# Expert stages of a hybrid transformer block: VectorE operations merged per chunk of tokens, and one step moved behind the positions

## The chip, the cores and the metric

The kernel runs on one core of a Trainium2 chip. The time is that of one execution on the device, in microseconds; the kernel before was run three times, and one more execution was taken with the hardware profiler. A core has a matrix engine (TensorE, PE in the rows), VectorE (DVE), ScalarE (ACT), GpSimd (POOL) and SyncE (SP), each with its own instruction queue. They meet only at semaphores.

## What is computed

Four residual layers on x of shape 4 x 512 x 256 (2048 tokens): a polynomial attention, a mixture of experts, a softmax attention, and the same mixture of experts again. The change touches only the mixture, which is called twice:

```
logits = flat @ router_w.T                         # 2048 x 32
scores = sqrt(softplus(logits))
_, idx = top_k(scores + expert_bias, 4)            # four experts of 32 for each token
topv   = take_along_axis(scores, idx); topv = topv / (topv.sum(-1) + 1e-20)
out    = sum over the four of  topv * (silu(clip(x@wg.T)) * clip(x@wu.T)) @ wd.T
out    = out + the same with one shared expert that every token uses
x      = x + out
```

## The kernel before

The tokens lie as 16 tiles of 128 rows. An expert stage (its tensors are named mix_a in the first call, mix_b in the second) has three parts.

**Routing.** The tiles are taken in four chunks of four. For each chunk TensorE turns the tiles (L1678) and forms the logits (L234); ScalarE copies them (L243), takes the absolute value (L245) and the exponential (L247); VectorE adds one and keeps the rounding (one_more, L254 and L256); ScalarE takes the logarithm (L265); VectorE completes the softplus (L273, L274); ScalarE takes the root (L281). VectorE then picks the top four (L289 to L298), compares the 32 expert numbers with them (the one-hot, hot, L302: one operation for each of the four tiles, 128 elements each) and sums to a mask (L305). TensorE turns the masks into ranks with seven small matmuls (L313 to L319), which its queue holds until ScalarE's L245 of the next chunk is done, and ScalarE copies the ranks out (take_ranks, L328), behind L247 of the next chunk. VectorE's positions (L338 to L347) adds ranks to counts, multiplies by hot (prod, L342: again four operations), sums over the experts (L344) and writes posi. GpSimd then sends each of the chunk's 16 pieces (4 tiles x 4 experts) with an indirect DMA into the table "dispatched" (send, L370): 64 in the stage, in one queue. The shared expert's matmuls and its VectorE work (L1898 to L1912) are spread over the rounds of the same loop, two and three rounds behind.

**Pairs.** When all 64 sends have landed, SyncE loads blocks of 128 rows, two at a time, 48 pairs. TensorE turns a pair (L1550), multiplies by gate and up weights (L1560), turns the hidden values of the pair two steps back (L1578) and multiplies by the down weights (L1569); VectorE clips and gates between (L1614 to L1662), ScalarE copies (L1586 to L1607), GpSimd stores the result rows (L1670). At steps 8, 14, 20 and 26 of this loop VectorE also computes the routing weights of one chunk (weights, L354 to L361), between its work of that step and that of the next; its first operation is the same product by tile, four times.

**Gathering back.** The four results of each token are loaded and added, scaled by the weights (L1970).

What sets the order: VectorE runs one queue in the order in which the loops are written. The routing loop has seven rounds b, and in each: softplus(b), top_experts(b), one_more(b+1), positions(b), then the norm of chunk b+2 and the shared expert's work. ScalarE's queue in round b is logarithm(b), root(b), the copies and exponent(b+1), take_ranks(b), deviation(b+2), which waits for VectorE's norm of chunk b+2, and the shared expert's sigmoid.

Of the kernel before, what the change touches and what calls it, by code (L numbers as in the profile page):

```python
# [16 lines left out]
ALU = mybir.AluOpType  # L17
# [3 lines left out]
P = 128  # L21
D = 256
NB, T = 4, 512
# [6 lines left out]
E, I, K = 32, 128, 4  # L30
# [84 lines left out]
class Routing:  # L115
# [168 lines left out]
    def top_experts(self, v, q):  # L284

        t, n = self.chunks[q]
        v.wait_ge(self.score_ready, q + 1)
        b4 = self.bias[:, :].rearrange("p (o e) -> p o e", o=1).broadcast_to((P, n, E))
        self.then(v, v.tensor_tensor(self.biased[:, 0:n, :], self.score[:, t:t + n, :], b4, ALU.add))  # L289
        v.memset(self.pad[:, :], 0.0)  # L290
        for j in range(n):
            last = v.max(self.top[:, j, :], self.biased[:, j, :])
        self.then(v, last)
        v.memset(self.pad[:, :], 0.0)
        for j in range(n):
            last = v.max_index(self.topi[:, j, :], self.top[:, j, :], self.biased[:, j, :])
        self.then(v, last)
        self.then(v, v.tensor_copy(self.topf[:, 0:n, :], self.topi[:, 0:n, 0:K]))  # L298
        for j in range(n):
            it = self.iota_e.rearrange("p (o e) -> p o e", o=1).broadcast_to((P, K, E))  # L300
            tk = self.topf[:, j, :].rearrange("p (k o) -> p k o", o=1).broadcast_to((P, K, E))
            last = v.tensor_tensor(self.hot[:, t + j], it, tk, ALU.is_equal)  # L302
        self.then(v, last)
        with self.nc.allow_low_precision(reason="zeros and ones, exact in bf16"):
            v.tensor_reduce(self.mask[:, 0:n, :], self.hot[:, t:t + n, :, :].rearrange("p t k e -> p t e k"), AX.X, ALU.add  # L305
                            ).then_inc(self.mask_ready, 1)
# [23 lines left out]
    def positions(self, v, q):  # L330

        t, n = self.chunks[q]
        hot = self.hot[:, t:t + n]
        prod, place, posf = (a[:, 0:n] for a in (self.prod, self.place, self.posf))
        v.wait_ge(self.rank_ready, q + 1)
        v.wait_ge(self.mask_ready, q + 1)
        c4 = self.place0[:, :].rearrange("p (o e) -> p o e", o=1).broadcast_to((P, n, E))
        self.then(v, v.tensor_tensor(self.place0[:, :], self.base[:, :], self.count[:, :], ALU.add))  # L338
        self.then(v, v.tensor_tensor(place, self.rank[:, E:(n + 1) * E].rearrange("p (t e) -> p t e", e=E), c4, ALU.add))
        self.then(v, v.tensor_tensor(self.count[:, :], self.count[:, :], self.rank[:, 0:E], ALU.add))  # L340
        for j in range(n):
            last = v.tensor_tensor(prod[:, j], hot[:, j], place[:, j:j + 1, :].broadcast_to((P, K, E)), ALU.mult)  # L342
        self.then(v, last)
        self.then(v, v.tensor_reduce(posf, prod, AX.X, ALU.add))  # L344
        v.tensor_copy(self.rows[:, t:t + n, D:D + K], self.topf[:, 0:n, :])
        v.tensor_copy(self.rows[:, t:t + n, D + K:ROW], self.res_c[:, t:t + n, :])
        v.tensor_copy(self.posi[:, t:t + n, :], posf).then_inc(self.pos_ready, 1)  # L347

    def weights(self, v, q):

        t, n = self.chunks[q]
        picked, total = self.picked[:, 0:n, :], self.total[:, 0:n]
        for j in range(n):
            last = v.tensor_tensor(self.prod[:, j], self.hot[:, t + j], self.score[:, t + j:t + j + 1, :].broadcast_to((P, K, E)),  # L354
                                   ALU.mult)
        self.then(v, last)
        self.then(v, v.tensor_reduce(picked, self.prod[:, 0:n], AX.X, ALU.add))  # L357
        self.then(v, v.tensor_reduce(total, picked, AX.X, ALU.add))
        self.then(v, v.tensor_scalar(total, total, 1e-20, None, ALU.add))
        self.then(v, v.reciprocal(total, total))  # L360
        self.then(v, v.tensor_tensor(self.weight[:, t:t + n, :], picked,  # L361
                                     total.rearrange("p (t o) -> p t o", o=1).broadcast_to((P, n, K)), ALU.mult))
# [1079 lines left out]
def experts(nc, sb, xs_d, y_d, down_d, tag):  # L1442
# [15 lines left out]
    with ExitStack() as ctx:  # L1458
# [7 lines left out]
        r = Routing(nc, ctx, sb, xs_d, tag)  # L1466
# [366 lines left out]
        def _(v):  # L1833
            v.wait_ge(set_up, 2)

            def norm(q):

                t, n = r.chunks[q]
                for k in range(t, t + n):
                    r.tile_stats(v, k)  # L1840
                r.variance(v, q)
                r.invert(v, q)
                for k in range(t, t + n):
                    r.standardise(v, k)
# [3 lines left out]
            def then(ins):  # L1848
                ins.then_inc(planned, 1)
                v.wait_ge(planned, chain.next())  # L1850

            def make_plan():

                v.wait_ge(r.done, r.own.n)
                n3 = count[:, :].rearrange("p (e o) -> p e o", o=1).broadcast_to((P, E, 16))
                s3 = steps.rearrange("p (o s) -> p o s", o=1).broadcast_to((P, E, 16))
                then(v.tensor_tensor(many[:, :, :], n3, s3, ALU.is_gt))
                then(v.tensor_reduce(tiles_e[:, :], many[:, :, :], AX.X, ALU.add))
                then(v.tensor_tensor_scan(ends[:, :], one_e[:, :], tiles_e[:, :], 0.0, ALU.mult, ALU.add))
                then(v.tensor_tensor(starts[:, :], ends[:, :], tiles_e[:, :], ALU.subtract))  # L1860

                then(v.tensor_scalar(hot_e[:, :], ends[:, :], iota_p, None, ALU.is_le))
                then(v.tensor_reduce(meta[:, 0:1], hot_e[:, :], AX.X, ALU.add))
                then(v.scalar_tensor_tensor(out=hot_e[:, :], in0=iota_e, scalar=meta[:, 0:1], in1=starts[:, :],
                                            op0=ALU.is_equal, op1=ALU.mult))
                then(v.tensor_reduce(meta[:, 1:2], hot_e[:, :], AX.X, ALU.add))
                then(v.scalar_tensor_tensor(out=hot_e[:, :], in0=iota_e, scalar=meta[:, 0:1], in1=count[:, :],
                                            op0=ALU.is_equal, op1=ALU.mult))
                then(v.tensor_reduce(meta[:, 7:8], hot_e[:, :], AX.X, ALU.add))
                then(v.tensor_tensor(meta[:, 2:3], iota_p, meta[:, 1:2], ALU.subtract))  # L1870
                then(v.tensor_scalar(meta[:, 2:3], meta[:, 2:3], float(SLOT), None, ALU.mult))
                then(v.tensor_tensor(meta[:, 7:8], meta[:, 7:8], meta[:, 2:3], ALU.subtract))
                then(v.scalar_tensor_tensor(out=meta[:, 3:4], in0=meta[:, 0:1], scalar=float(REG), in1=meta[:, 2:3],
                                            op0=ALU.mult, op1=ALU.add))
                then(v.tensor_scalar(meta[:, 4:5], meta[:, 0:1], float(E), None, ALU.is_lt))
                then(v.tensor_tensor(meta[:, 5:6], meta[:, 3:4], meta[:, 4:5], ALU.mult))
                then(v.tensor_scalar(meta[:, 6:7], meta[:, 0:1], float(E - 1), None, ALU.min))
                v.tensor_scalar(diag[:, :], ident, meta[:, 0:1], None, ALU.mult)
                v.tensor_scalar(diag_n[:, :], ident, meta[:, 7:8], None, ALU.mult).then_inc(meta_ready, 1)
# [27 lines left out]
            def shared_add(b):  # L1907

                for j in range(TJ):
                    n = TJ * b + j  # L1910
                    v.wait_ge(y_psum, n + 1)
                    v.tensor_tensor(X[:, n, :], X[:, n, :], p_y[j % 2], ALU.add).then_inc(x_added, 1)  # L1912
# [6 lines left out]
            for b in range(ROUNDS):  # L1919
                if b < NB:  # L1920
                    r.softplus(v, b)
                    r.top_experts(v, b)
                if b + 1 < NB:
                    r.one_more(v, b + 1)
                if b < NB:
                    r.positions(v, b)
                if b == PLAN - 1:
                    make_plan()
                if b + 2 < NB:
                    norm(b + 2)  # L1930
                if b == PLAN:
                    take_plan()
                if 0 <= b - L_HID < NB:
                    shared_hidden(b - L_HID)
                if 0 <= b - L_ADD < NB:
                    shared_add(b - L_ADD)
# [20 lines left out]
            with v.Fori(0, NT // BACK) as g:  # L1957
                for pair in range(BACK // 2):
                    before = (K - 1) * (BACK * g + 2 * pair)
                    for k in range(K):  # L1960
                        for i in range(2):
                            q = 2 * pair + i
                            n = BACK * g + q
# [87 lines left out]
```

## Time and profile before

| | value |
|---|---|
| runs | 1382.08, 1390.45, 1395.98 us; median 1390.45 us |
| profiled execution | 1387.36 us, its span 1385.7 us |
| PE busy | 1015.9 us, 73% of the span |
| VectorE busy | 760.3 us, 55%, 2422 instructions |
| ScalarE busy | 571.9 us, 41% |
| GpSimd busy | 434.7 us, 31% |
| mean granted clock of TensorE | 0.834 of full speed |

The profile is one execution. Busy shares are averages over stages with different limits; a matmul's end is modelled, so a busy PE is not a PE at its peak. In the page's slices the two expert stages are plain to see: GpSimd's digits rise in both, and the DMA throughput falls to 100 to 150 GB/s. The spans used below are, in us from the span's start: routing 324 to 436 and 1046 to 1158, pairs 440 to 610 and 1162 to 1332.

### The profile page before, as it was taken

The page shows a single profiled execution, that of the slowest core. Times are in us where ns is not written, and L with a number is a line of the kernel's source. Part 1 is how long each engine was busy: PE and PEld are TensorE (multiplying, and loading weights), DVE is VectorE, ACT ScalarE, POOL GpSimd, SP SyncE. Part 2 cuts the span into 40 slices and gives each one's busy share as a digit, 9 for nine tenths or more (in the row PEclk, how much of TensorE's full clock was granted, in tenths as well). Part 3 has the DMA queues.
Part 4 walks back from the last instruction along what each step waited for, and adds up shares of the span by engine and source line. Part 5 has one row for each costly group of instructions (what it writes and reads, how often), then busy time and mean ns, then how long its engine had stood idle before and what let it go on. Part 6 is the DMA issues. An engine that isn't in the chain of part 4 may idle for free. (4 is left out here: it accounts for less than half of the span.)

```text
span 1385.7 us, 22989 instructions
## 1 busy us (share of the span) xinstructions
PE 1015.9 (73%) x6816; PEld 694.6 (50%) x6816; DVE 760.3 (55%) x2422; ACT 571.9 (41%) x1061; POOL 434.7 (31%) x469
## 2 busy tenths in 40 slices
PE   4798988895456998980568969879694556989960
PEld 2444554453323887870344635546353324878850
DVE  4656465634663665657682453723715663666647
ACT  2465555672520444440316517247064411444430
POOL 1313122310674454660401102002000773555650
PEclk8788889895577999995788989979896578999985
DMA  9999970003223444426000000000003223444426
GB/s 363 414 413 414 414 337 1 1 1 127 86 102 102 129 127 123 146 61 244 30 1 4 2 4 2 0 3 0 3 2 127 102 106 99 134 124 128 148 79 258
DMA packets 71540, 171.88 MB, mean 124 GB/s; under 512 B 12066, under 2 KB 41714, under 8 KB 70908
## 3 DMA queue, kind: packets, MB, share of 16 engines
q1 hardware_dynamic: 56072, 136.43, 27.0%
q0 software_dynamic: 15360, 34.13, 7.0%
q8 instruction: 54, 0.88, 0.3%
q14 instruction: 54, 0.44, 0.1%
HBM read 64.91 MB, written 113.97 MB: 129 GB/s over the span
## 5 line engine op out<-in xcount | busy, mean ns | idle before, releaser
L1670 POOL DMA_INDIRECT results<-rows_mix_b_sb,toi_mix_b_sb x96 | 94.5, 984 | 93.5 <-ACT rows_mix_b_sb L1607 74.9
L1670 POOL DMA_INDIRECT results<-rows_mix_a_sb,toi_mix_a_sb x96 | 94.0, 979 | 95.0 <-ACT rows_mix_a_sb L1607 76.3
L546 ACT ACTIVATE s_a_sb<-ps 128x1024 f32<-128x1024 f32 x96 | 84.4, 881 | 91.1 <-PE ps L719 91.1
L719 PE MATMUL ps<-qT_a_sb,kT_a_sb 32*128 32x256 f32 (+1 forms) x768 | 108.0, 405 | 9.0 <-ACT kT_a_sb L598 5.4
L1180 ACT ACTIVATE pr_b_sb<-ps 128x1024 f32<-128x1024 f32 x96 | 84.1, 881 | 63.6 <-PE ps L1300 51.3
L868 DVE TENSOR_TENSOR pr_a_sb<-s_a_sb 128x1024 f32<-128x1024 f32 x64 | 61.6, 962 | 84.6 <-POOL s_a_sb L509 79.6
L509 POOL TENSOR_SCALAR_AFFINE_SELECT s_a_sb<-s_a_sb 128x512 f32<-128x512 f32 x64 | 49.5, 774 | 168.7 <-ACT s_a_sb L546 168.4
L1560 PE MATMUL ps<-Wgu_sb,xT_mix_a_sb 128*128 x384 | 96.8, 398 | 0.0
L1560 PE MATMUL ps<-Wgu_sb,xT_mix_b_sb 128*128 x384 | 96.1, 396 | 0.0
L1399 DVE TENSOR_REDUCE nm_b_sb<-ps 128x2 f32<-128x256 f32 (+3 forms) x128 | 94.1, 813 | 1.1 <-PE ps L1275 1.1
L719 PEld LDWEIGHTS ps<-qT_a_sb,kT_a_sb 32*128 32x128 f32 x768 | 68.1, 206 | 49.5 <-issue 36.4
L1099 POOL TENSOR_TENSOR qk_b_sb<-qk_b_sb,stk_b_sb 128x512 f32<-128x512 f32 x16 | 18.6, 1162 | 223.5 <-ACT stk_b_sb L1151 223.4
L1297 PE MATMUL ps<-st_b_sb 99*128 99x256 bf16 (+1 forms) x384 | 70.0, 277 | 22.1 <-issue 10.9
L370 POOL DMA_INDIRECT dispatched<-rows_mix_a_sb,posi_mix_a_sb x64 | 63.1, 986 | 47.2 <-DVE posi_mix_a_sb L347 28.0
L1560 PEld LDWEIGHTS ps<-Wgu_sb,xT_mix_a_sb 128*128 128x128 f32 x384 | 73.2, 201 | 8.8
L1273 PE MATMUL ps<-st_b_sb 96*128 96x128 bf16 (+3 forms) x256 | 62.6, 304 | 20.3 <-DVE nm_b_sb L1399 14.1
L370 POOL DMA_INDIRECT dispatched<-rows_mix_b_sb,posi_mix_b_sb x64 | 62.4, 974 | 47.1 <-DVE posi_mix_b_sb L347 27.9
L1560 PEld LDWEIGHTS ps<-Wgu_sb,xT_mix_b_sb 128*128 128x128 f32 x384 | 72.6, 199 | 8.7
L1614 DVE TENSOR_SCALAR gu_mix_a_sb<-ps 128x512 f32<-128x512 f32 x48 | 33.2, 691 | 63.9 <-PE ps L1560 63.9
L1614 DVE TENSOR_SCALAR gu_mix_b_sb<-ps 128x512 f32<-128x512 f32 x48 | 33.2, 691 | 62.6 <-PE ps L1560 62.6
L1297 PEld LDWEIGHTS ps<-st_b_sb 99*128 99x128 bf16 x384 | 38.2, 104 | 50.0 <-issue 32.7
L734 PE MATMUL ps<-pr_a_sb,Vs_a_sb 128*32 128x256 f32 (+1 forms) x768 | 60.3, 390 | 2.3 <-DVE z_a_sb L880 1.8
(364 smaller groups left out, 2340.1 us busy)
## 6 DMA issues: line engine op xcount, KB each, us to landing
dispatched<-wqkv_a_sb SPq DMA_DIRECT2D x4, 16896.0 KB, 95.0
xs_mix_a_sb<-dispatched SPq DMA_DIRECT2D x96, 132.0 KB
xs_mix_b_sb<-dispatched SPq DMA_DIRECT2D x96, 132.0 KB
Wgu_sb<-gate_up SPq DMA_DIRECT2D x1, 8448.0 KB, 78.4
Wd_mix_a_sb<-down SPq DMA_DIRECT2D x1, 4224.0 KB, 13.7
Wd_mix_b_sb<-down SPq DMA_DIRECT2D x1, 4224.0 KB
xT_all_mix_a_sb<-results SPq DMA_DIRECT2D x8, 512.0 KB, 6.7
rows_mix_a_sb<-results SPq DMA_DIRECT2D x8, 512.0 KB, 7.2
```

The source lines that it names most:

```text
L370: pool.indirect_dma_start(self.xs_d, bass.IndirectOffsetOnAxis(ap=self.posi[:, t, k:k + 1], axis=0), self.rows[:, t, :], None).then_inc(se ...
L546: act.activation(s2[:, u % 3, :, 0:w], scores[u % 2][:, :, 0:w], ACT.Square).then_inc(s_read, 1)
L719: mm = pe.matmul(scores[u % 2][:, i, 0:w], kT[r:r + 32, b % 2, chunk, i % 2, mt * P:(mt + 1) * P], qT[r:r + 32, b % 2, chunk, qc * 256 + o ...
L734: mm = pe.matmul(oacc[c % 2][32 * i:32 * i + 32, off:off + w], Vs[:, b % 2, mt, 4 * g + i, :], pr[:, u % 3, i, 0:w], start=(mt == 0), stop ...
L868: v.tensor_tensor(pr[:, u % 3, :, 0:w], s, s, ALU.mult).then_inc(pD_ready, 1)
L1180: act.activation(pr[:, (u - 1) % 3, :, 0:w], src, ACT.Exp).then_inc(p_ready, 1)
L1273: pe.matmul(ps[:, bank, 0:(j + 1) * P], st[0:KS, 0, h, j * P:(j + 1) * P], st[0:KS, 1, h, 0:(j + 1) * P], start=True, stop=False)
L1297: mm = pe.matmul(scores[(u - 1) % 2][:, i, 0:w], st[0:KR, 1, h, mt * P:(mt + 1) * P], st[0:KR, 0, h, qc * 256 + off:qc * 256 + off + w], s ...
L1399: v.tensor_reduce(nm[:, j, 2 * hp:2 * hp + 2], ps[:, bank:bank + 2, 0:(j + 1) * P], AX.X, ALU.max, negate=True).then_inc(m_read, 1)
L1560: mm = pe.matmul(p_gu[p % 2][:, i, :], xT[:, p % 2, i, c, :], up[i][c], start=(c == 0), stop=(c == 1))
L1614: v.tensor_scalar(gu[:, p % 2], p_gu[p % 2], CLIP, -CLIP, ALU.min, ALU.max).then_inc(t_clip, 1)
L1670: pool.indirect_dma_start(y_d, CLS(ap=toi[:, p % RING, i:i + 1], axis=0), ys[:, p % RING, i, :], None, bounds_check=NRES - 1, oob_is_err=F ...
```

## The change

Three kinds of edit, all in the expert stage. The four operations by tile become one operation over the chunk in three places: hot in top_experts, prod in positions, prod in weights; each computes the same 512 elements for every partition. In the routing loop one_more(b+1) is issued behind positions(b) (in round 3 there is no one_more, and the plan's steps stay behind the positions). The shared expert stays where it was, two and three rounds behind.

```diff
--- before.py
+++ after.py
@@ -296,11 +296,9 @@
             last = v.max_index(self.topi[:, j, :], self.top[:, j, :], self.biased[:, j, :])
         self.then(v, last)
         self.then(v, v.tensor_copy(self.topf[:, 0:n, :], self.topi[:, 0:n, 0:K]))
-        for j in range(n):
-            it = self.iota_e.rearrange("p (o e) -> p o e", o=1).broadcast_to((P, K, E))
-            tk = self.topf[:, j, :].rearrange("p (k o) -> p k o", o=1).broadcast_to((P, K, E))
-            last = v.tensor_tensor(self.hot[:, t + j], it, tk, ALU.is_equal)
-        self.then(v, last)
+        it = self.iota_e.rearrange("p (o e) -> p o e", o=1).broadcast_to((P, n * K, E))
+        tk = self.topf[:, 0:n, :].rearrange("p t (k o) -> p (t k) o", o=1).broadcast_to((P, n * K, E))
+        self.then(v, v.tensor_tensor(self.hot[:, t:t + n].rearrange("p t k e -> p (t k) e"), it, tk, ALU.is_equal))
         with self.nc.allow_low_precision(reason="zeros and ones, exact in bf16"):
             v.tensor_reduce(self.mask[:, 0:n, :], self.hot[:, t:t + n, :, :].rearrange("p t k e -> p t e k"), AX.X, ALU.add
                             ).then_inc(self.mask_ready, 1)
@@ -338,9 +336,8 @@
         self.then(v, v.tensor_tensor(self.place0[:, :], self.base[:, :], self.count[:, :], ALU.add))
         self.then(v, v.tensor_tensor(place, self.rank[:, E:(n + 1) * E].rearrange("p (t e) -> p t e", e=E), c4, ALU.add))
         self.then(v, v.tensor_tensor(self.count[:, :], self.count[:, :], self.rank[:, 0:E], ALU.add))
-        for j in range(n):
-            last = v.tensor_tensor(prod[:, j], hot[:, j], place[:, j:j + 1, :].broadcast_to((P, K, E)), ALU.mult)
-        self.then(v, last)
+        p4 = place.rearrange("p t (k e) -> p t k e", k=1).broadcast_to((P, n, K, E))
+        self.then(v, v.tensor_tensor(prod, hot, p4, ALU.mult))
         self.then(v, v.tensor_reduce(posf, prod, AX.X, ALU.add))
         v.tensor_copy(self.rows[:, t:t + n, D:D + K], self.topf[:, 0:n, :])
         v.tensor_copy(self.rows[:, t:t + n, D + K:ROW], self.res_c[:, t:t + n, :])
@@ -350,10 +347,8 @@
 
         t, n = self.chunks[q]
         picked, total = self.picked[:, 0:n, :], self.total[:, 0:n]
-        for j in range(n):
-            last = v.tensor_tensor(self.prod[:, j], self.hot[:, t + j], self.score[:, t + j:t + j + 1, :].broadcast_to((P, K, E)),
-                                   ALU.mult)
-        self.then(v, last)
+        s4 = self.score[:, t:t + n, :].rearrange("p t (k e) -> p t k e", k=1).broadcast_to((P, n, K, E))
+        self.then(v, v.tensor_tensor(self.prod[:, 0:n], self.hot[:, t:t + n], s4, ALU.mult))
         self.then(v, v.tensor_reduce(picked, self.prod[:, 0:n], AX.X, ALU.add))
         self.then(v, v.tensor_reduce(total, picked, AX.X, ALU.add))
         self.then(v, v.tensor_scalar(total, total, 1e-20, None, ALU.add))
@@ -1920,12 +1915,11 @@
                 if b < NB:
                     r.softplus(v, b)
                     r.top_experts(v, b)
-                if b + 1 < NB:
-                    r.one_more(v, b + 1)
-                if b < NB:
                     r.positions(v, b)
                 if b == PLAN - 1:
                     make_plan()
+                if b + 1 < NB:
+                    r.one_more(v, b + 1)
                 if b + 2 < NB:
                     norm(b + 2)
                 if b == PLAN:
```

VectorE's queue in round 0 of the first expert stage, from the one-hot on; hot, prod and mask are as above, place the position table, posf and posi the positions, plus and ex what one_more writes. Before:

```order
L302 TENSOR_TENSOR hot_mix_a_sb<-const_sb,topf_mix_a_sb 128x128 x4
L305 TENSOR_REDUCE mask_mix_a_sb<-hot_mix_a_sb 128x128
L254 TENSOR_SCALAR plus_mix_a_sb<-ex_mix_a_sb 128x128
L256 SCALAR_TENSOR_TENSOR ex_mix_a_sb<-plus_mix_a_sb,ex_mix_a_sb 128x128
L338 TENSOR_TENSOR place_mix_a_sb<-base_mix_a_sb,count_mix_a_sb 128x32
L339 TENSOR_TENSOR place_mix_a_sb<-rank_mix_a_sb,place_mix_a_sb 128x128
L340 TENSOR_TENSOR count_mix_a_sb<-count_mix_a_sb,rank_mix_a_sb 128x32
L342 TENSOR_TENSOR prod_mix_a_sb<-hot_mix_a_sb,place_mix_a_sb 128x128 x4
L344 TENSOR_REDUCE posf_mix_a_sb<-prod_mix_a_sb 128x16
L345 COPY rows_mix_a_sb<-topf_mix_a_sb 128x4x4
L346 COPY rows_mix_a_sb<-const_sb 128x4x4
L347 CAST posi_mix_a_sb<-posf_mix_a_sb 128x16
```

The same place after the change:

```order
L301 TENSOR_TENSOR hot_mix_a_sb<-const_sb,topf_mix_a_sb 128x512
L303 TENSOR_REDUCE mask_mix_a_sb<-hot_mix_a_sb 128x128
L336 TENSOR_TENSOR place_mix_a_sb<-base_mix_a_sb,count_mix_a_sb 128x32
L337 TENSOR_TENSOR place_mix_a_sb<-rank_mix_a_sb,place_mix_a_sb 128x128
L338 TENSOR_TENSOR count_mix_a_sb<-count_mix_a_sb,rank_mix_a_sb 128x32
L340 TENSOR_TENSOR prod_mix_a_sb<-hot_mix_a_sb,place_mix_a_sb 128x512
L341 TENSOR_REDUCE posf_mix_a_sb<-prod_mix_a_sb 128x16
L342 COPY rows_mix_a_sb<-topf_mix_a_sb 128x4x4
L343 COPY rows_mix_a_sb<-const_sb 128x4x4
L344 CAST posi_mix_a_sb<-posf_mix_a_sb 128x16
L254 TENSOR_SCALAR plus_mix_a_sb<-ex_mix_a_sb 128x128
L256 SCALAR_TENSOR_TENSOR ex_mix_a_sb<-plus_mix_a_sb,ex_mix_a_sb 128x128
```

The two rows of one_more (L254, L256) have moved from ahead of the positions to behind them, and each group of four operations on 128 elements is one on 512.

VectorE's queue in the pair loop, behind step 8 of the first expert stage, where the weights of chunk 0 are computed; gu, sg and h are the gated hidden values. Before:

```order
L354 TENSOR_TENSOR prod_mix_a_sb<-hot_mix_a_sb,score_mix_a_sb 128x128 x4
L357 TENSOR_REDUCE picked_mix_a_sb<-prod_mix_a_sb 128x16
L358 TENSOR_REDUCE total_mix_a_sb<-picked_mix_a_sb 128x4
L359 TENSOR_SCALAR total_mix_a_sb<-total_mix_a_sb 128x4
L360 RECIPROCAL total_mix_a_sb<-total_mix_a_sb 128x4
L361 TENSOR_TENSOR weight_mix_a_sb<-picked_mix_a_sb,total_mix_a_sb 128x16
L1619 TENSOR_TENSOR sg_mix_a_sb<-sg_mix_a_sb,gu_mix_a_sb 128x256
L1634 TENSOR_TENSOR to_mix_a_sb<-xs_mix_a_sb,tile_e_mix_a_sb 128x8
L1626 TENSOR_TENSOR h_mix_a_sb<-sg_mix_a_sb,gu_mix_a_sb 128x256
```

The same place after the change:

```order
L351 TENSOR_TENSOR prod_mix_a_sb<-hot_mix_a_sb,score_mix_a_sb 128x512
L352 TENSOR_REDUCE picked_mix_a_sb<-prod_mix_a_sb 128x16
L353 TENSOR_REDUCE total_mix_a_sb<-picked_mix_a_sb 128x4
L354 TENSOR_SCALAR total_mix_a_sb<-total_mix_a_sb 128x4
L355 RECIPROCAL total_mix_a_sb<-total_mix_a_sb 128x4
L356 TENSOR_TENSOR weight_mix_a_sb<-picked_mix_a_sb,total_mix_a_sb 128x16
L1614 TENSOR_TENSOR sg_mix_a_sb<-sg_mix_a_sb,gu_mix_a_sb 128x256
L1629 TENSOR_TENSOR to_mix_a_sb<-xs_mix_a_sb,tile_e_mix_a_sb 128x8
L1621 TENSOR_TENSOR h_mix_a_sb<-sg_mix_a_sb,gu_mix_a_sb 128x256
```

Nothing is moved here; the first row is one operation in place of four, and the gate (sg) and hidden (h) products of the next step follow it in the queue as before.

## Rows read from the trace of the kernel before

**Rows 1.** Chain of waits, second expert stage: start us, us, what.

```profile
1071.77 0.91 DVE prod_mix_b_sb L342 x4
1072.70 0.70 DVE posf_mix_b_sb L344
...
1074.61 1.05 POOL dispatched L370
...
1153.95 0.96 POOL dispatched L370
```

**Rows 2.** Groups of GpSimd: count, then busy us, mean ns, idle before, releasers.

```profile
L370 POOL DMA_INDIRECT dispatched<-rows_mix_a_sb,posi_mix_a_sb x64 | 63.1, 986 | 47.2 <-DVE posi_mix_a_sb L347 28.0 <-issue 19.2
L370 POOL DMA_INDIRECT dispatched<-rows_mix_b_sb,posi_mix_b_sb x64 | 62.4, 974 | 47.1 <-DVE posi_mix_b_sb L347 27.9 <-issue 19.2
```

**Rows 3.** Timeline, round 0 of the second stage: start us, us, engine, line, operation.

```profile
1066.27 1.02 DVE L305 TENSOR_REDUCE mask_mix_b_sb<-hot_mix_b_sb 128x128 bf16<-128x512 f32 x1
...
1068.94 0.29 PE L313 MATMUL ps<-mask_mix_b_sb,before_bf_sb 128*128 128x128 bf16 x1 [0.71 <-ACT ex_mix_b_sb L245]
...
1070.41 0.28 ACT L328 ACTIVATE rank_mix_b_sb<-ps 128x160 f32<-128x160 f32 x1
1070.53 0.23 DVE L254 TENSOR_SCALAR plus_mix_b_sb<-ex_mix_b_sb 128x128 f32<-128x128 f32 x1 [3.24 <-ACT ex_mix_b_sb L247]
...
1071.00 0.18 DVE L338 TENSOR_TENSOR place_mix_b_sb<-base_mix_b_sb,count_mix_b_sb 128x32 f32<-128x32 f32 x1
```

**Rows 4.** Groups of VectorE by shape: products of 512 elements, columns as above.

```profile
L868 DVE TENSOR_TENSOR pr_a_sb<-s_a_sb 128x512 f32<-128x512 f32 x32 | 22.0, 688 | 15.8 <-POOL s_a_sb L509 15.3 <-issue 0.4
...
L856 DVE TENSOR_TENSOR qk_a_sb<-qk_a_sb,std_a_sb 128x512 f32<-128x512 f32 x16 | 11.5, 718 | 0.5
```

**Rows 5.** Timeline of VectorE, behind step 8 of the second pair loop.

```profile
1191.60 0.89 DVE L354 TENSOR_TENSOR prod_mix_b_sb<-hot_mix_b_sb,score_mix_b_sb 128x128 f32<-128x128 f32 x4
```

**Rows 6.** Timeline of TensorE there: the turns of three pairs, one turn of h.

```profile
1191.53 0.60 PE L1550 MATMUL ps<-const_sb,xs_mix_b_sb 128*128 128x128 f32 x4
...
1195.02 0.44 PE L1578 MATMUL ps<-const_sb,h_mix_b_sb 128*128 128x128 f32 x2 [0.29 <-DVE h_mix_b_sb L1626]
1197.06 0.63 PE L1550 MATMUL ps<-const_sb,xs_mix_b_sb 128*128 128x128 f32 x4 [1.60 <-issue]
...
1202.02 0.60 PE L1550 MATMUL ps<-const_sb,xs_mix_b_sb 128*128 128x128 f32 x4
```

**Rows 7.** Timeline of TensorE: turns around the third and fourth weights.

```profile
1238.59 0.63 PE L1550 MATMUL ps<-const_sb,xs_mix_b_sb 128*128 128x128 f32 x4
...
1244.02 0.63 PE L1550 MATMUL ps<-const_sb,xs_mix_b_sb 128*128 128x128 f32 x4 [1.58 <-issue]
...
1247.29 0.60 PE L1550 MATMUL ps<-const_sb,xs_mix_b_sb 128*128 128x128 f32 x4
...
1260.30 0.60 PE L1550 MATMUL ps<-const_sb,xs_mix_b_sb 128*128 128x128 f32 x4
...
1265.67 0.74 PE L1550 MATMUL ps<-const_sb,xs_mix_b_sb 128*128 128x128 f32 x4 [1.44 <-issue]
```

**Rows 8.** Busy us of each engine, granted clock (PEclk), DMA, behind four of the weights.

```profile
498.10:501.50 3.40, 3.39 (x10) 2.92 (x11) 0.06 (x1) 0.60 (x1) 1.96 (x2) 0.51 0.54 144
...
1197.10:1200.50 3.40, 3.40 (x12) 2.81 (x13) 0.00 (x0) 0.60 (x1) 1.97 (x2) 0.60 0.53 136
...
1244.00:1247.40 3.40, 3.38 (x19) 3.04 (x20) 1.05 (x6) 0.86 (x2) 1.97 (x2) 1.00 0.61 174
1265.70:1269.10 3.40, 3.40 (x11) 2.86 (x12) 0.15 (x2) 0.60 (x1) 1.78 (x2) 0.55 0.52 155
```

**Rows 9.** Timeline of GpSimd, first stage: a send beside L342, a send beside L1901.

```profile
381.73 1.08 POOL L370 DMA_INDIRECT dispatched<-rows_mix_a_sb,posi_mix_a_sb  x1 [0.30 <-issue]
...
415.54 1.38 POOL L370 DMA_INDIRECT dispatched<-rows_mix_a_sb,posi_mix_a_sb  x1 [0.30 <-issue]
```

**Rows 10.** Timeline of VectorE at that last send: a product of 512 elements.

```profile
415.40 0.69 DVE L1901 TENSOR_TENSOR s_gu_mix_a_sb<-s_sg_mix_a_sb,s_gu_mix_a_sb 128x512 f32<-128x512 f32 x1 [0.69 <-ACT s_sg_mix_a_sb L1782]
```

## The prediction, on record before the run

> **What bounds the kernel now.** I read the chain of waits first, then the groups of GpSimd, then the timeline of the two expert stages, and last the granted clock in short windows of the pair loop.
>
> In the routing part, 112 us in each stage, the chain runs through one product and one reduction of VectorE and then through GpSimd alone: the first send starts at 1074.61, the last, the 64th, at 1153.95 [rows 1], and behind its landing come the first loads of the pairs. The queue of sends is never held again: all the idle time that VectorE's positions cause there, 28.0 us in one stage and 27.9 in the other, lies ahead of the first send (in each stage it is one wait, for chunk 0), and the rest is 19.2 us of issue between sends [rows 2]. So of everything that VectorE does for routing only what stands ahead of chunk 0's posi is on the path. The positions of chunks 1 to 3 have 16 sends each as cover, 16 x 1.26 us = 20 us ((1153.95 - 1074.61) / 63 = 1.26).
>
> In the pair loop TensorE sets the pace: it takes a new pair at 1244.02 and the next at 1247.29, 3.27 us apart [rows 7]. The exceptions are the four steps in each stage where VectorE computes the weights of a chunk. There the next pair comes 1197.06 - 1191.53 = 5.53 us after the one before [rows 6], because the weights stand ahead of the hidden product that TensorE's turn of h waits for: the wait at 1195.02 is put down to h, and behind it 1.60 us of issue follow (TensorE reads the next pair's expert numbers only once it has passed that wait), which in other steps lie under matmuls [rows 6]. A delay of h there is a delay of every pair behind it. Then comes a second loss: behind the first weights of the second stage the granted clock is 0.60 over 3.4 us, and the step takes 1202.02 - 1197.06 = 4.96 us in place of 3.27, 1.69 us more [rows 6, 7, 8]. I read the window behind each of the eight weights: in six the clock had fallen towards the lower of its levels, 1.2 GHz (0.51 to 0.66 over my window), in two it stayed at 1.00, 2.4 GHz; three of the six and one of the two stand in [rows 8].
>
> **The change part by part.**
>
> *Four products to one.* The trace of before has 512-element products of two SBUF operands: 688 ns at the least and 718 ns where an operand is broadcast [rows 4]. The new ones are broadcast in a middle dimension, which lies between; I take 0.70 us, and 0.03 to the next operation. The four small ones take 0.91 us in a row, and the next operation starts 0.93 us behind their start [rows 1]; in the pair loop they take 0.89 [rows 5]. So one merge is worth 0.93 - 0.73 = 0.20 us, with 0.18 and 0.22 as its bounds.
>
> The Trainium skill's page VectorE: DVE Perf Modes says under "The DRAIN you can't avoid" that the next operation does not start until the pipe is empty, which by its own next section holds only for held operations. By the first alone, four products of about 0.29 us would cost 1.16, and a merge would bring about 0.43, an estimate. The trace disagrees, since the four took 0.91 in all: they overlap, and 0.20 stands.
>
> *Where it counts.* hot of chunk 0: nothing. The mask is done at 1067.29, and TensorE's ranks start at 1068.94 because its queue waits for ScalarE's L245 [rows 3]; cover 1.65 us, and if it were gone the merge would bring 0.20. prod of chunk 0: on the path, 0.20 us in each stage. hot and prod of chunks 1 to 3: nothing, under the 20 us of sends. prod of weights: on the path eight times, 8 x 0.20 = 1.6 us, in full, since h, the turn of h, the 1.60 of issue and the next pair follow one another.
>
> *one_more behind positions.* Before, it starts at 1070.53, and the first operation of positions at 1071.00, although the ranks are there at 1070.41 + 0.28 = 1070.69 [rows 3]. Without it that operation starts some 0.04 behind the ranks, at 1070.73: 0.27 us earlier, in each stage. Its bounds are 0 (if take_ranks comes later) and 0.31. Who waits for one_more now? ScalarE's logarithm of the next chunk, about 2.3 us later than before. But in ScalarE's queue that logarithm is behind the deviation of chunk b+2 (in round 2 behind the shared expert's sigmoid), which waits for VectorE's work that comes behind positions in both versions. And should it come later, the 20 us of sends cover it. Nothing.
>
> *GpSimd beside longer products.* A send takes 0.96 us as a rule [rows 1]; beside the four small products of L342 it took 1.08, and beside the 512-element product of L1901 1.38, 0.42 more [rows 9, 10]. So VectorE slows sends, and the sends are on the path. All 128 sends together take 63.1 + 62.4 = 125.5 us against 128 x 0.96 = 122.9: 2.6 us is all that this costs now [rows 2]. Twelve groups of small products (hot and prod of chunks 1 to 3, two stages) become 12 long ones. At the worst each costs a send 0.42: 5.0 us, so up to +4.3 over the at least 0.7 that their neighbours pay now (an estimate: half of them at 0.12). The 16 long products of the shared expert in the same stretches (two in each of eight rounds) slowed six sends by 0.05 to 0.42 in my reading of the timeline, 1.3 us in all, 0.08 for each, so that 12 would cost 1.0. I take +0.3, with 0 and 4.3 as bounds.
>
> Here the Trainium skill speaks against the change: SBUF — State Buffer, "SBUF: two separate sides", says that the pair of ports that VectorE and GpSimd share is an exclusive lock, held for a whole instruction, against VectorE operations with two SBUF inputs too. The trace agrees so far that sends are longer beside such products. By that rule alone one long product can block a send for its whole 0.69 us, 12 of them for 8.3 us, an estimate; the longest loss in the trace is 0.42.
>
> *Without the clock* the sum is 2 x (0.20 + 0.27) + 1.6 - 0.3 = 2.2 us.
>
> *The clock behind the weights.* In the second stage it fell behind steps of 5.53 us and of 1265.67 - 1260.30 = 5.37 us, and held behind one of 1244.02 - 1238.59 = 5.43 us [rows 6, 7]. The steps before a fall and before none are thus almost alike in length. With 0.20 us less the longest step becomes 5.33 us, below the shortest that was followed by a fall. If length decided alone, all six falls would go: 6 x 1.69 = 10.1 us. Since 5.37 fell and 5.43 held it does not decide alone. I choose four of six: 4 x 1.69 = 6.8 us; the ends are 0 and 10.1.
>
> **Sum.** 2.2 + 6.8 = 9.0 us. Against the profiled execution (1387.4 us, a span of 1385.7 and 1.7 around it) that gives 1378.4. That execution lies 3.1 us under the median of the three runs, 1390.45; on the scale of that median the forecast is 1381.4, and I say 1381.
>
> **The rivals.**
>
> *The clock falls as before* (all six, or all but one). For it: the stalls shrink by only 4%, and 5.37 fell. Against it: two of eight already hold at the present length. Only 2.2 us are left, up to 3.9 with one fall less: 1387 to 1388. Chance 0.25.
>
> *h was not the last to come.* The path in the step with weights goes through something of equal length, so that 0.20 off VectorE moves nothing, and the ranks come no earlier than one_more ends. For it: 1.60 us of issue stand between h and the next pair, and I see only their end. Against it: the chain of waits goes through the products in both places. Then 0.4 for the first product is left: 1390. Chance 0.07.
>
> *Slower: sends blocked by the long products.* If each of the 12 meets a send at the full 0.42, +4.3 us in place of +0.3, and the clock gives nothing: -(0.94 + 1.6) + 4.3 = +1.8 us, 1392. It decides from 2.5 us of lost send time upward. For it: 1.38 beside L1901. Against it: 16 such products cost 1.3 us in all. Chance 0.08.
>
> *The likeliest*, with three to six falls gone: 1378 to 1383. Chance 0.60.
>
> **How the numbers follow.** The range reaches from the likeliest with all six falls gone, 1378, less the 5 us by which a median of few runs can lie lower (the three runs of before are 14 us apart), 1373, to the rival with the old clock, 1388, and the next above it: 1390. One per cent, 13.9 us, is about what a measurement of this kernel can tell from no change. Faster by over 1% needs under 1376.5: all six falls gone and a low draw, 0.19. Slower by over 1% needs more than 1404; no case gives it, 0.02. The rest, 0.79, lies within.
>
> **What would show it.** The products as one row of 0.69 to 0.72 us in all three places. positions of chunk 0 starting within 0.1 us of the ranks, and the first send 0.4 to 0.5 us earlier behind the stage's start. The steps with weights 5.2 to 5.35 us long, and the window behind them at 1.00 in more than two of eight, with 3.27 us for that step. GpSimd's sends at a sum of 125 to 127 us. The forecast is wrong if the clock falls behind as many weights as before (then near 1388), if the steps keep their 5.5 us, or if sends sum to 129 us or more.

## The result

| | before | after |
|---|---|---|
| median (20 runs each) | 1391.7 us (1381.2 to 1411.71) | 1381.05 us (1375.52 to 1408.93) |
| profiled execution: span | 1385.7 us | 1378.3 us |
| mean granted clock | 0.834 | 0.836 |
| VectorE instructions | 2422 | 2350 |

The ratio of after to before is 0.9938, with a 95% interval of 0.9916 to 0.996: 8.6 us less, 5.6 to 11.7. The medians are of all 20 executions; the ratio leaves out those in the chip's slower state, over 1.5% above the fastest of the same kernel. Forecast were 9.0 us less.

The chain of waits of the kernel after has the same form. Its groups of GpSimd (count, busy us, mean ns, idle before and releasers):

```profile
L365 POOL DMA_INDIRECT dispatched<-rows_mix_a_sb,posi_mix_a_sb x64 | 63.2, 987 | 46.7 <-DVE posi_mix_a_sb L344 27.5 <-issue 19.2
L365 POOL DMA_INDIRECT dispatched<-rows_mix_b_sb,posi_mix_b_sb x64 | 62.7, 979 | 46.6 <-DVE posi_mix_b_sb L344 27.4 <-issue 19.2
```

The one wait for the first positions is 0.5 us shorter in each stage than in [rows 2], and the sends themselves take 125.9 us in place of 125.5. The timeline of round 0 in the second stage shows where the 0.5 us come from:

```profile
1069.74 0.28 ACT L326 ACTIVATE rank_mix_b_sb<-ps 128x160 f32<-128x160 f32 x1
1070.06 0.19 DVE L336 TENSOR_TENSOR place_mix_b_sb<-base_mix_b_sb,count_mix_b_sb 128x32 f32<-128x32 f32 x1 [3.64 <-ACT rank_mix_b_sb L326]
...
1070.84 0.69 DVE L340 TENSOR_TENSOR prod_mix_b_sb<-hot_mix_b_sb,place_mix_b_sb 128x512 f32<-128x512 f32 x1
1071.56 0.69 DVE L341 TENSOR_REDUCE posf_mix_b_sb<-prod_mix_b_sb 128x16 f32<-128x512 f32 x1
```

Positions start 0.04 us behind the end of the ranks (1070.02), where it was 0.31 [rows 3], and the reduction 0.72 us behind the start of the product, where it was 0.93 [rows 1]. In the pair loop the product of weights reads the same:

```profile
1212.12 0.68 DVE L351 TENSOR_TENSOR prod_mix_b_sb<-hot_mix_b_sb,score_mix_b_sb 128x512 f32<-128x512 f32 x1
1212.84 0.69 DVE L352 TENSOR_REDUCE picked_mix_b_sb<-prod_mix_b_sb 128x16 f32<-128x512 f32 x1
```

The timeline of TensorE in the pair loop, around the second weights of the second stage (a turn of a pair, the turn of h, two turns of pairs), answers to [rows 6]:

```profile
1212.05 0.60 PE L1545 MATMUL ps<-const_sb,xs_mix_b_sb 128*128 128x128 f32 x4
...
1215.33 0.44 PE L1573 MATMUL ps<-const_sb,h_mix_b_sb 128*128 128x128 f32 x2
...
1217.22 0.63 PE L1545 MATMUL ps<-const_sb,xs_mix_b_sb 128*128 128x128 f32 x4 [1.45 <-issue]
...
1220.50 0.60 PE L1545 MATMUL ps<-const_sb,xs_mix_b_sb 128*128 128x128 f32 x4
```

A step is the time from one turn of a pair to the next. This one, with weights in it, takes 1217.22 - 1212.05 = 5.17 us, and the one behind it 3.28: no fall of the clock. Windows of 3.4 us behind four of the eight weights, columns as in [rows 8]; the other four also read 1.00:

```profile
481.60:485.00 3.40, 3.27 (x18) 2.94 (x19) 1.12 (x7) 0.76 (x3) 1.96 (x2) 1.00 0.60 168
503.40:506.80 3.40, 3.27 (x11) 2.76 (x12) 0.16 (x2) 0.60 (x1) 1.96 (x2) 0.60 0.49 129
526.50:529.90 3.40, 3.28 (x19) 2.96 (x20) 1.22 (x7) 0.86 (x3) 1.96 (x2) 1.00 0.67 204
...
1217.10:1220.50 3.40, 3.28 (x19) 2.95 (x20) 1.18 (x7) 0.82 (x3) 1.97 (x2) 1.00 0.67 205
```

One fall is left of six. It stands behind the only long step, 5.54 us (the others are 5.12 to 5.22), and VectorE's timeline shows what lengthened that one: the gate product waits 0.26 us behind the last operation of weights, where it is 0.03 or 0.04 elsewhere.

```profile
500.12 0.18 DVE L356 TENSOR_TENSOR weight_mix_a_sb<-picked_mix_a_sb,total_mix_a_sb 128x16 f32<-128x16 f32 x1
500.55 0.43 DVE L1614 TENSOR_TENSOR sg_mix_a_sb<-sg_mix_a_sb,gu_mix_a_sb 128x256 f32<-128x256 f32 x1 [0.26 <-DVE weight_mix_a_sb L356]
```

From the first turn of a pair to the last, the two loops are 168.25 and 167.21 us long before, 163.77 and 160.74 after: 10.9 us less. With the 0.96 us of the first sends and the 0.4 that the sends lost, that is 11.5 us; the two stages, from their first statistics to their last sum, are 11.4 us shorter together. The span is only 7.3 us shorter, because the first attention, which both kernels share, took 6.2 us more in the execution profiled after and the second 2.0 less.

### The profile page after: what moved, and what is told of

Its sections match the earlier page's. It is cut to its first block and busy times, and to the rows that moved or that the text cites. A ratio compares the mean times of both kernels' runs of the same rounds, so it can differ in the third digit from the quotient of the medians.

```text
span 1378.3 us, 22917 instructions
## 1 busy us (share of the span) xinstructions
PE 1011.9 (73%) x6816; PEld 690.6 (50%) x6816; DVE 756.5 (55%) x2350; ACT 571.9 (41%) x1061; POOL 434.1 (31%) x469
## 5 line engine op out<-in xcount | busy, mean ns | idle before, releaser
L1555 PE MATMUL ps<-Wgu_sb,xT_mix_b_sb 128*128 x384 | 91.9, 383 | 0.0
L1292 PE MATMUL ps<-st_b_sb 99*128 99x256 bf16 (+1 forms) x384 | 69.2, 275 | 22.3 <-DMA st_b_sb<-maxima 11.3
```

The costliest lines, as they stand in the source:

```text
L1292: mm = pe.matmul(scores[(u - 1) % 2][:, i, 0:w], st[0:KR, 1, h, mt * P:(mt + 1) * P], st[0:KR, 0, h, qc * 256 + off:qc * 256 + off + w], s ...
L1555: mm = pe.matmul(p_gu[p % 2][:, i, :], xT[:, p % 2, i, c, :], up[i][c], start=(c == 0), stop=(c == 1))
```

## The experiments

Two rivals besides the forecast's theory (1: the length of the stall behind the weights, and the clock's fall behind it) were put to the test: that the routing part brought the gain and the clock fell less by chance (2), and that it is the merge itself, the smaller number of operations, and not the length (3). Ratios are to runs of the kernel before on the same chip, which is not the same chip for all experiments. "Falls" counts the windows of 3.4 us behind the eight weights in which the granted clock is below 1.00.

### Each part alone

Weights alone merged, on the kernel before:

```diff
-        for j in range(n):
-            last = v.tensor_tensor(self.prod[:, j], self.hot[:, t + j], self.score[:, t + j:t + j + 1, :].broadcast_to((P, K, E)),
-                                   ALU.mult)
-        self.then(v, last)
+        s4 = self.score[:, t:t + n, :].rearrange("p t (k e) -> p t k e", k=1).broadcast_to((P, n, K, E))
+        self.then(v, v.tensor_tensor(self.prod[:, 0:n], self.hot[:, t:t + n], s4, ALU.mult))
```

> The kernel before, with the product of weights alone merged. Theory 1 (the stall behind the weights: 0.20 us or more off each of the eight, and with it most of the falls of the granted clock in the step behind): nearly the whole gain, 8 to 9 us of the 8.6 us measured for the full change (ratio 0.993 to 0.995); steps with weights 5.1 to 5.35 us, granted clock 1.00 behind at least six of eight. Theory 2 (the gain is that of the routing part, and the clock behind the weights fell less by chance): 0 to 2 us, ratio 0.998 to 1.002, falls behind about six of eight again.

Measured: 1379.29 us, ratio 0.9937 (0.990 to 0.9973), the whole gain. Seven steps of 5.12 to 5.23 us, one of 5.52 (its product began 0.35 us later behind the turn); no falls.

The reverse, the full change with this edit undone:

> The full change with the four products of weights put back. Theory 1: first send about 0.5 us earlier behind each stage's start, and no more: 1 us or less, ratio 0.998 to 1.001; the steps with weights 5.4 to 5.55 us and the clock fallen behind about six of eight. Theory 2: ratio 0.993 to 0.995.

Measured: 1393.04 us, ratio 1.0025 (0.9986 to 1.0063). The first sends stand 27.89 and 27.81 us behind the first statistics of their stages, as with the full change (27.87, 27.80) and 0.47 earlier than before (28.36, 28.27), so this part does what it was reckoned to do; a microsecond of 1390 lies within the interval. Steps of 5.33 to 5.59 us, six falls of eight. Theory 2 falls with these two runs. The shortest of these steps is one that a fall follows: 1278.08 - 1272.75 = 5.33 us, and 4.96 for the step behind it.

```profile
1272.75 0.60 PE L1547 MATMUL ps<-const_sb,xs_mix_b_sb 128*128 128x128 f32 x4
...
1278.08 0.63 PE L1547 MATMUL ps<-const_sb,xs_mix_b_sb 128*128 128x128 f32 x4 [1.41 <-issue]
```

one_more alone moved, run once:

```diff
-                if b + 1 < NB:
-                    r.one_more(v, b + 1)
                 if b < NB:
                     r.positions(v, b)
+                if b + 1 < NB:
+                    r.one_more(v, b + 1)
```

> The kernel before with one_more alone moved behind positions; all products by tile. Theory 1: the first operation of positions 0.04 us behind the ranks instead of 0.31, the first send 28.1 us behind the stage's first statistics (28.36 and 28.27 before, 27.87 and 27.80 with the full change), falls of the clock behind about six of the eight weights. Rival (the move brings nothing, and all 0.48 us of the first send come from the merged product): 28.3.

Measured: first sends at 28.08 and 28.00 us, 0.28 and 0.27 earlier. The timeline has the ranks' copy end at 1075.72 and the first operation of positions start at 1075.76:

```profile
1075.44 0.28 ACT L328 ACTIVATE rank_mix_b_sb<-ps 128x160 f32<-128x160 f32 x1
1075.76 0.19 DVE L338 TENSOR_TENSOR place_mix_b_sb<-base_mix_b_sb,count_mix_b_sb 128x32 f32<-128x32 f32 x1 [3.44 <-ACT rank_mix_b_sb L328]
```

So 0.27 of the 0.48 us is the move and 0.20 the merged product. Five falls of eight. The one execution took 1392.63 us, against 1391.81 for one of the kernel before on the same chip; single runs can't tell these apart.

### Length or number of operations

The full change with one, and with two, small operations more in weights:

```diff
         self.then(v, v.tensor_scalar(total, total, 1e-20, None, ALU.add))
+        self.then(v, v.tensor_scalar(total, total, 1.0, None, ALU.mult))
```

> The full change with one more small operation (a multiplication by one, about 0.20 us with its gap) in each of the eight weights. Theory 1: steps with weights about 5.35 us, as long as the shortest of before: 1.6 us lost by the delays alone, and some of the clock's falls back (one to four of eight); ratio to before 0.994 to 0.999. Theory 3 (what counts is that there are fewer instructions or fewer operations with two SBUF operands, not the length): at most 1.6 us lost, no more falls than with the full change (one of eight), ratio 0.994 to 0.996.

Measured: 1391.83 us, ratio 0.9998 (0.9965 to 1.0031). One operation of 0.20 us gives back the whole gain, within the interval; that is more than Theory 1 had expected (0.994 to 0.999), because the steps came to 5.47 to 5.55 us, and one to 5.33, where about 5.35 was expected. Four falls.

> The full change with two such operations, about 0.41 us in each of the eight weights. Theory 1: steps with weights about 5.55 us, as long as the longest of before, and the clock fallen behind six or more of eight: the time of before or up to 2 us over it less the 1 us of the routing part, ratio 0.998 to 1.003. Theory 3: 3.3 us lost against the full change, one fall of eight, ratio 0.995 to 0.997.

Measured: 1395.99 us, ratio 1.0022 (0.9981 to 1.0062), steps of 5.77 to 5.90, five falls; from the reduction to the end of weights it is 2.19 us, 0.67 more than in the full change, not the 0.41 that I had put in. In all eight the second of the two added operations took 0.43 us, the first 0.17; why is open. So this run tests a stall 0.67 us longer.

```profile
1196.90 0.17 DVE L355 TENSOR_SCALAR total_mix_b_sb<-total_mix_b_sb 128x4 f32<-128x4 f32 x1
1197.11 0.43 DVE L356 TENSOR_SCALAR total_mix_b_sb<-total_mix_b_sb 128x4 f32<-128x4 f32 x1
```

Five falls are also fewer than the six or more expected. Four windows show that length is not all: behind steps of 5.85 and 5.80 us there is no fall (the first two), behind steps of 5.83 and 5.89 there is one (the last two).

```profile
505.40:508.80 3.40, 3.32 (x19) 2.99 (x20) 1.18 (x7) 0.82 (x3) 1.96 (x2) 1.00 0.48 127
527.50:530.90 3.40, 3.30 (x19) 2.97 (x20) 1.22 (x7) 0.86 (x3) 1.96 (x2) 1.00 0.54 163
549.60:553.00 3.40, 3.31 (x11) 2.86 (x12) 0.28 (x2) 0.64 (x2) 1.65 (x2) 0.53 0.56 161
1200.80:1204.20 3.40, 3.32 (x11) 2.82 (x12) 0.20 (x2) 0.60 (x1) 1.97 (x2) 0.58 0.57 165
```

The kernel before, its four products kept, with one operation less (the addition of 1e-20 is left out):

```diff
-        self.then(v, v.tensor_scalar(total, total, 1e-20, None, ALU.add))
```

> The kernel before with its four products and without the addition of 1e-20 in weights (left out): about 0.20 us less in each of the eight, as much as the merge takes off. Theory 1 (length): the same as the merge alone, steps 5.1 to 5.35 us, falls behind at most two or three of eight, ratio 0.992 to 0.996. Theory 3 (the merge itself): 1.6 us from the delays and six falls as before, ratio 0.998 to 1.001.

Measured: 1380.14 us, ratio 0.9916 (0.9881 to 0.9951). Seven steps of 5.13 to 5.18 us, one of 5.52, no falls: the same as the merge, without it. Theory 3 falls.

### The same kernels once more

Both kernels were profiled a second time, to see how far the falls are chance.

> The full change, profiled a second time. Theory 1: at most two falls behind the eight weights, steps of 5.1 to 5.25 us but for single ones held up otherwise. Theory 2 (chance): as many as six.

> The kernel before, profiled a second time. Theory 1: four to eight falls behind the eight weights, steps of 5.35 to 5.6 us. Theory 2 (chance): two or fewer.

Measured: after again 1381.28 us (one execution of before on that chip took 1391.81), seven steps of 5.11 to 5.24 and one of 5.54, one fall, behind that one. Before again 1403.7 us, steps of 5.36 to 5.58, five falls (the first attention took 23.6 us more in this execution than in the first profile of before, so its time says nothing on the change). Nine profiles taken together, 72 steps (the one with two operations more is left out, and so are the two kernels below, whose steps are built differently):

| length of the step with weights | steps | falls behind them |
|---|---|---|
| 5.11 to 5.24 us (full change twice, merge alone, one operation less) | 28 | 0 |
| 5.33 to 5.59 us (before twice, routing part, move alone, one operation more, and the four long ones of the line above) | 44 | 28 |

### Taking the stall apart

On the kernel before, TensorE reads the next pair's expert numbers ahead of its wait for h, not behind it; VectorE's program is untouched:

```diff
-            weights = {}
+            weights = {0: weights_of(pe, 0)}
             for p in range(STEPS):
                 for q in at_step(p, 0):
-                    weights[q] = weights_of(pe, q)
                     turn_x(pe, q)
...
+                for q in at_step(p + 1, 0):
+                    weights[q] = weights_of(pe, q)
                 for q in at_step(p, L_TH):
                     turn_h(pe, q)
```

> The kernel before, with TensorE's reading of the next pair's expert numbers issued ahead of its wait for h instead of behind it; VectorE's program is untouched and its weights as long as before. Theory 1 (h late, then 1.6 to 2.0 us of issue behind it, then a fall): the step with weights 3.6 to 4.0 us instead of 5.5, the clock at 1.00 behind all eight, about 8 x 1.7 + 6 x 1.7 = 24 us, ratio 0.980 to 0.986. Rival (TensorE's other operands or VectorE's clip of the step hold the next pair as long): steps over 5 us still, ratio 0.996 to 1.002.

Measured: 1376.17 us, ratio 0.986 (0.9821 to 0.9899), no falls, with weights as long as before. TensorE's timeline around the second weights of the second stage:

```profile
1209.32 0.60 PE L1550 MATMUL ps<-const_sb,xs_mix_b_sb 128*128 128x128 f32 x4
...
1212.70 0.44 PE L1578 MATMUL ps<-const_sb,h_mix_b_sb 128*128 128x128 f32 x2 [0.19 <-DVE h_mix_b_sb L1626]
1212.97 0.60 PE L1550 MATMUL ps<-const_sb,xs_mix_b_sb 128*128 128x128 f32 x4
```

The next pair follows the turn of h by 0.27 us, not by 2.04, and the step takes 3.65 us. The step behind it takes 3.71 (the next turn of a pair stands at 1216.68), as the late products catch up. On the mean of the eight, the two steps together are 0.9 us longer than two steps of 3.27, where a step with weights was 2.2 us too long by itself, apart from the clock. So of the 2.2 us about 1.3 were never VectorE's: they were TensorE's reading of numbers, put in the open by a short lateness of h. The two loops are 21.7 us shorter than before in the profiles. The expectation of 24 us had not counted the 0.4 to 0.6 us by which each following step is long.

### Taking weights out of the loop

The full change, with the weights computed while the sends run:

```diff
                 if b == PLAN:
+                    r.weights(v, 0)
                     take_plan()
+                    r.weights(v, 1)
+                if b == PLAN + 1:
+                    r.weights(v, 2)
                 if 0 <= b - L_HID < NB:
                     shared_hidden(b - L_HID)
                 if 0 <= b - L_ADD < NB:
                     shared_add(b - L_ADD)
+            r.weights(v, 3)
...
-                for b in [b for b in range(NB) if WEIGH_AT[b] == p]:
-                    r.weights(v, b)
```

> The full change with the weights of all chunks taken out of the pair loop and computed while the sends run, in gaps in which VectorE waits for TensorE (two around the taking of the plan, one in the round behind, one behind the last round). Theory 1 (the stalls and the clock's falls behind them are the cost of weights): no step of the pair loops over 3.4 us but those at their starts, no fall of the clock inside them, 16 steps' excess gone: 8 x 1.9 us of delay and the one to three falls left, 1362 to 1367 us, ratio 0.978 to 0.984. Rival (the DVE work moved beside the sends slows them or makes the plan late): sends of the stages longer by over 2 us in sum, ratio 0.985 or more.

Measured: 1364.66 us, ratio 0.978 (0.9745 to 0.9816). That is 16 us under the full change by the medians and 22 by the ratios. Its loops (busy us of each engine over each loop, then granted clock; before, the same windows are 168.1 and 167.2 us long with 0.95) and its sends:

```profile
447.50:601.50 154.00, 151.34 (x822) 133.00 (x823) 90.84 (x409) 75.02 (x180) 83.74 (x86) 0.98 0.46 139
1151.70:1304.80 153.10, 150.51 (x822) 132.69 (x823) 90.94 (x408) 74.99 (x180) 84.11 (x86) 0.98 0.47 140
```

```profile
L365 POOL DMA_INDIRECT dispatched<-rows_mix_a_sb,posi_mix_a_sb x64 | 63.9, 998 | 46.7 <-DVE posi_mix_a_sb L344 27.5 <-issue 19.2
L365 POOL DMA_INDIRECT dispatched<-rows_mix_b_sb,posi_mix_b_sb x64 | 62.7, 980 | 46.6 <-DVE posi_mix_b_sb L344 27.4 <-issue 19.2
```

The loops are 17.2 us shorter than after the change. The sends, with eight more long products beside them, take 126.6 us, 0.7 more than in the first profile of the full change and 0.4 more than in its second. This version beats both kernels.

## Why the prediction was right

*The products.* 0.93 us became 0.72 in both places, 0.21 for the forecast 0.20; one product takes 682 to 693 ns for the 0.70 taken.

*The routing part.* 0.20 + 0.27 were forecast for each stage; 0.49 and 0.47 were measured, and the move alone gives 0.27. hot of chunk 0 brought nothing, as the ranks still wait for ScalarE: the mask is done at 1066.42 and the ranks start at 1068.27 in the kernel after.

*GpSimd beside longer products.* Forecast was +0.3 us with 4.3 as the far bound; the sends take 0.4 more in the first pair of profiles and 1.1 more in the second (126.2 against 125.1). The rival in which they decide is out. The exclusive lock of the Trainium skill's page SBUF — State Buffer, "SBUF: two separate sides", would have allowed 8.3 us, by the prediction's estimate. In the two profiles of the full change, of the 24 long products that run beside sends one, which began 0.20 us ahead of its send, cost it 0.37 us (1.33 in place of 0.96); those that began inside a send cost it 0.10 at most. The price that the prediction took as the worst for one send, 0.42 us, was too small: beside a product of the shared expert one took 1.47, 0.51 more.

*The step with weights.* This term was mis-sized. "8 x 0.20 = 1.6 us" took the delay of h as the whole effect. The eight steps together went from 43.9 to 41.6 us, 2.3 less, and the seven undisturbed ones became 0.33 shorter on the mean, which put them at 5.12 to 5.22 us, below the 5.2 to 5.35 forecast. h came 0.20 us earlier on the mean; the other 0.13 lies between the turn of h and the next pair, 1.99 to 2.06 us before in seven of eight, and 1.85 to 1.95 after. The mechanism (h, then the issue behind it, then the pair) holds, as the run with the early numbers shows; that the issue is not of constant length was overlooked.

*The clock.* Forecast were four of six falls gone and 6.8 us; five went, 8.4 us at 1.69 each. The reason given, that steps shorter than the shortest before a fall (5.37) would hold, stood on four hundredths of a microsecond, and on two with the longest step of all: that was 5.55 us, in the first stage, and not the 5.53 of the second. It would not have carried: in the run of the routing part a step of 5.33 us was followed by a fall. It was the 0.13 us that was not forecast that brought the steps clear, to 5.12 to 5.22. And four of six was a choice between the ends, not worked out; that it came so near was partly luck. That the falls go with the longer stall, and not with chance or with the merge, the runs bear out from both sides: 0 falls of 28 at that length, 28 of 44 at the old one, whether the 0.2 us came from a merge or from an operation left out, and back with one operation more. No step between 5.24 and 5.33 us was measured, so where the falls begin is not known. In the two profiles about three quarters of the gain is the clock, and one quarter is work.

*Sum.* 9.0 us forecast, 8.6 by the ratio. The parts were 2.2 + 6.8 forecast, and in the two profiles 0.96 + 2.3 - 0.4 + 8.4 = 11.3 us of the 11.4 by which the stages shrank. So the parts came out larger than forecast in this pair of executions, while the ratio of many gave 8.6, with 11.3 still inside its interval. The rival with the clock as before would have given 1387 to 1388, and the one in which h isn't last is refuted by the merge alone. What could be known ahead and was not used: the 1.60 us of issue in [rows 6] was the larger part of the stall, and a product's 0.2 us the smaller.

## What to carry to other kernels

When a queue waits in order, look at what the engine does between the end of that wait and its next useful instruction: what was hidden under its matmuls came into the open here as 1.60 us when h was 0.29 us late [rows 6], and moving it ahead of the wait was worth more here (1.4%) than making the late producer shorter (0.6%). A stall on TensorE cost its own length here, 2.2 us, and often 1.69 more in the step behind it, when the granted clock fell; a few tenths of a microsecond off the stall were then worth far more than they are long, and for the same reason one small operation lost them again. Work that does not depend on a loop belongs where its engine waits anyway: here 16 us, 1.2%, by the medians, for one call per chunk moved.

## What was not expected

One small operation of VectorE more or less (0.20 us) moved the step by about 0.33 us, not by 0.20, because the time from the turn of h to the next pair changed with it: 1.84 to 1.96 us at steps of 5.1 to 5.25 and again at 5.8 to 5.9, 1.96 to 2.15 in 38 of the 44 steps between. In the trace's records of TensorE's own queue it is the second of the two reads of an expert number: 0.40 to 0.56 us in those 38 steps, 0.29 to 0.30 in all others. Its length goes with when it starts behind the turn of the pair. The 38 long reads start at 4.25 to 4.46 us and, but for one, all end at 4.79 to 4.87, whenever they began; the reads of the steps at 5.1 to 5.25 end by 4.55, those of the steps at 5.8 to 5.9 start from 4.80 on, and all are short. So a long read looks like one that is held up until a certain moment of the step, and 0.20 us off or 0.67 on took it out of the way; that is argued from these times, not shown by a run of its own. What holds it there stays open, and so does why it is short in the six other steps, all with the fourth weights of the second stage; reads of SyncE from the same table are not it, since 23 of the 38 long ones overlap none.

That the clock falls behind 28 of 44 stalls of nearly one length, and behind five of eight when the stalls are 0.3 us longer still, shows that something besides the length decides. The runs don't settle what. Nor was the hold-up of 0.26 us in one step of the full change explained: it came at the same place, the second weights of the first stage, in both profiles.
